# Down adapters' ranks: from split float32r products on every column tile to float32 products on kept activations, in two blocks per half

## The diff under test

The ranks of the down adapter are made as those of gate and up are. For each tile and each of the four sequences of a half there is one float32 product of 16 weight columns with 128 moving columns, read from the unsplit activations, into the sequence's own strip of 32 rows. They are gathered in two blocks per half: tiles 0 to 5 after up of tile 6, and tiles 6 to 10 before down of tile 10. To hold them, the unsplit activations have six buffers in place of two. After the second block ScalarE and VectorE split the 16 rows of each strip, two products with the 0/1 matrix stack them, and ScalarE copies the result to the operand of `down_lora`. In the first half the 0/1 product stands ahead of the second half's first gate; in the second half it stands ahead of the last three products of the last down. GpSimd's and VectorE's splitting of the adapter's weights is gone, and the loops over tiles on TensorE, ScalarE and VectorE are written out.

```diff
 
@@ -89,9 +90,12 @@
         rt = sb("rt", [P, 6, NB, E])
         rs1 = sb("rs1", [P, 8, NB])
         gates = sb("gates", [P, NB, E])
+        cursor[0] = -(-cursor[0] // WHOLE) * WHOLE
+        early_act = cursor[0]
         gated = sb("gated", [P, NB, E, R])
         gh_hi = sb("gh_hi", [P, TOK], F32R)
         gh_lo = sb("gh_lo", [P, TOK], F32R)
+        assert cursor[0] - early_act >= ACTS * H * 4
         early = cursor[0]
         lora1 = sb("lora1", [R1, 2, D])
...
-        ad = sb("ad", [P, 2, HB, G4, R], F32R, at=region + 28 * KB)
         dn_hi = sb("dn_hi", [P, KC, H], F32R, at=region)
         dn_lo = sb("dn_lo", [P, KC, H], F32R, at=region + 8 * KB)
 
         act_hi = sb("act_hi", [P, 2, H], F32R, at=region2 + 16 * KB)
         act_lo = sb("act_lo", [P, 2, H], F32R, at=region2 + 20 * KB)
-        act = sb("act", [P, 2, H], at=region2 + 24 * KB)
+        act = sb("act", [P, ACTS, H], at=early_act)
         silu_g = sb("silu_g", [P, 2, H], at=region2 + 28 * KB)
...
-            def t_select(h, u, bank):
+            def t_select(k, u, bank):
 
                 pe.wait_ge(a_sel, 1)
                 pe.wait_ge(v_zero, 2)
-                pe.wait_ge(a_th, h + 1)
-                pe.wait_ge(v_tl, h + 1)
+                pe.wait_ge(v_z, k + 1)
                 nc.tensor.matmul(ps[:, bank], sel[:, 2 * u], z_hi[:], start=True, stop=False, skip_group_check=True)
...
-            def t_down(q, s, first):
-                n = 2 * q + s
-                pe.wait_ge(a_ah, n + 1)
-                pe.wait_ge(v_al, n + 1)
-                pe.wait_ge(p_ad, n + 1)
-                pe.wait_ge(v_ad, n + 1)
-                for p in range(2):
-                    cols = slice(p * 2 * BT, (p + 1) * 2 * BT)
-                    out = ps[:, TDOWN, cols]
-                    w = ad[:, s, 2 * p:2 * p + 2].rearrange("p b g r -> p (b g r)")
-                    nc.tensor.matmul(out, w, act_hi[:, s, cols], start=(first and p == 0), stop=False,
-                                     skip_group_check=True)
-                    last = nc.tensor.matmul(out, w, act_lo[:, s, cols], start=False, stop=False,
-                                            skip_group_check=True)
-                return last
-
-            def down(q, s, first=False):
+            def t_down(h, tiles):
+                pe.wait_ge(ld_ad, 16 * NB)
+                pe.wait_ge(v_act, NJ * h + tiles[-1] + 1)
+                if h == 1 and tiles[0] == 0:
+                    pe.wait_ge(v_z, 3)
+                for j in tiles:
+                    for b in range(HB):
+                        row, cols = b * 2 * R, slice(b * BT, (b + 1) * BT)
+                        last = nc.tensor.matmul(ps[row:row + R, TDOWN, cols], adr[:, HB * h + b, j],
+                                                act[:, j % ACTS, cols], start=(j == 0), stop=(j == NJ - 1),
+                                                skip_group_check=True, tile_position=(0, row))
+                last.then_inc(s_td, 1)
+
+            def down_part(q, s, o, first=False):
                 n = 2 * q + s
                 pe.wait_ge(a_wd, n + 1)
                 pe.wait_ge(v_wd, n + 1)
+                pe.wait_ge(a_ah, n + 1)
+                pe.wait_ge(v_al, n + 1)
+                return three(ps[:, DOWN + o], wd_hi[:, s, o * P:(o + 1) * P], wd_lo[:, s, o * P:(o + 1) * P],
+                             act_hi[:, s], act_lo[:, s], first, False)
+
+            def down(q, s, first=False):
                 for o in range(KC):
-                    last = three(ps[:, DOWN + o], wd_hi[:, s, o * P:(o + 1) * P], wd_lo[:, s, o * P:(o + 1) * P],
-                                 act_hi[:, s], act_lo[:, s], first, False)
+                    last = down_part(q, s, o, first)
                 last.then_inc(s_d, 1)
 
             def down_lora(h):
                 pe.wait_ge(p_bd, 2 * (h + 1))
-                pe.wait_ge(v_tl, 3 + 2 * h)
+                pe.wait_ge(a_td, h + 1)
                 for o in range(KC):
...
@@ -626,11 +626,13 @@
                     return (n0 + j) // 2, (n0 + j) % 2
 
                 y_ready(4 + h)
+                if h == 1:
...
-                t_down(*at(0), True)
                 down(*at(0), first=True)
                 gate(*at(2), h)
                 if h == 0:
                     pe.wait_ge(a_tg, 2)
                     t_select(1, 1, SPARE)
                 if h == 1:
-                    pe.wait_ge(v_tm, 2)
+                    pe.wait_ge(v_tm, 1)
                     out_three(0, 0, SPARE)
                 up(*at(2), h)
                 if h == 1:
                     out_three(0, 1, SPARE)
-                t_down(*at(1), False)
                 down(*at(1))
                 if h == 1:
                     out_three(0, 2, SPARE)
 
-                with pe.Fori(0, 4) as i:
-                    for k in range(2):
-                        q, s = at(3 + k)
-                        gate(q + i, s, h)
-                        up(q + i, s, h)
-                        q, s = at(2 + k)
-                        t_down(q + i, s, False)
-                        down(q + i, s)
-                if h == 1:
-                    out_three(0, 3, SPARE)
-                t_down(*at(NJ - 1), False).then_inc(s_td, 1)
-                down(*at(NJ - 1))
+                for j in range(3, NJ):
+                    gate(*at(j), h)
+                    up(*at(j), h)
+                    if j == ACTS:
+                        t_down(h, range(ACTS))
+                    down(*at(j - 1))
+                    if h == 1 and j == ACTS:
+                        out_three(0, 3, SPARE)
+                t_down(h, range(ACTS, NJ))
+                if h == 0:
+                    down(*at(NJ - 1))
+                else:
+                    for o in range(KC):
+                        if o == KC - 1:
+                            pe.wait_ge(a_silu, 2 * NJ)
+                            t_select(3, 0, GATE)
+                        last = down_part(*at(NJ - 1), o)
+                    last.then_inc(s_d, 1)
             down_lora(1)
...
-            def z_split(h):
-                bank = (UP, SPARE)[h]
+            def z_split(k):
+                bank = (UP, SPARE, TDOWN, TDOWN)[k]
+                rank_rows = 2 * R if k < 2 else R
                 act_e.wait_ge(v_zero, 2)
-                act_e.wait_ge(s_ta, h + 1)
-                if h == 1:
-                    act_e.wait_ge(s_sel, 2)
+                if k < 2:
+                    act_e.wait_ge(s_ta, k + 1)
+                else:
+                    act_e.wait_ge(s_td, 2 * (k - 1))
+                if k > 0:
+                    act_e.wait_ge(s_sel, (0, 2, 4, 5)[k])
                 for b in range(HB):
-                    rows, cols = slice(b * 2 * R, (b + 1) * 2 * R), slice(b * BT, (b + 1) * BT)
-                    last = nc.scalar.activation(z_hi[rows, cols], ps[rows, bank, cols], ACT.Copy, scale=0.5)
-                last.then_inc(a_th, 1)
+                    rows, cols = slice(b * 2 * R, b * 2 * R + rank_rows), slice(b * BT, (b + 1) * BT)
+                    nc.scalar.activation(z_hi[rows, cols], ps[rows, bank, cols], ACT.Copy, scale=0.5).then_inc(a_z, 1)
+
+            def stacked_down(h, bank):
+                act_e.wait_ge(s_sel, 5 + h)
+                cast(td[:], ps[:, bank]).then_inc(a_td, 1)
 
...
             def act_up(q, s):
                 n = 2 * q + s
                 dve.wait_ge(s_u, n + 1)
                 dve.wait_ge(a_silu, n + 1)
-                if not (isinstance(q, int) and q == 0):
-                    dve.wait_ge(a_ah, n - 1)
-                    dve.wait_ge(v_al, n - 1)
-                TT(act[:, s], silu_g[:, s], ps[:, UP], ALU.mult).then_inc(v_act, 1)
+                h, j = n // NJ, n % NJ
+                if j >= ACTS:
+                    dve.wait_ge(a_ah, n - ACTS + 1)
+                    dve.wait_ge(v_al, n - ACTS + 1)
+                    dve.wait_ge(s_td, 2 * h + 1)
+                elif h == 1:
+                    dve.wait_ge(a_ah, NJ)
+                    dve.wait_ge(v_al, NJ)
+                    dve.wait_ge(s_td, 2)
+                TT(act[:, j % ACTS], silu_g[:, s], ps[:, UP], ALU.mult).then_inc(v_act, 1)
 
             def act_split(q, s):
                 dve.wait_ge(a_ah, 2 * q + s + 1)
                 dve.wait_ge(v_act, 2 * q + s + 1)
-                lo_of(act_lo[:, s], act[:, s], act_hi[:, s]).then_inc(v_al, 1)
+                lo_of(act_lo[:, s], act[:, (2 * q + s) % NJ % ACTS], act_hi[:, s]).then_inc(v_al, 1)
 
             def whole_result(h, c):
                 dve.wait_ge(s_l1[h], c + 1)
                 nc.vector.tensor_copy(y[:, c, half(h)], ps[:, 4 * h + c]).then_inc(v_yf, 1)
...
-            def z_split(h):
-                bank = (UP, SPARE)[h]
-                dve.wait_ge(a_th, h + 1)
+            def z_split(k):
+                bank = (UP, SPARE, TDOWN, TDOWN)[k]
+                rank_rows = 2 * R if k < 2 else R
                 for b in range(HB):
```

(122 more changed lines are left out.)

## The computation

```python
def lora_add(base, inp, A, B):
    Ab = A[layer_idx][lora_indices]
    Bb = B[layer_idx][lora_indices]
    t = jnp.einsum('bri,bni->bnr', Ab, inp)
    return base + jnp.einsum('bor,bnr->bno', Bb, t) * SCALE
gate = lora_add(jnp.einsum('bnh,fh->bnf', x, W_gate), x, A_gate, B_gate)
up = lora_add(jnp.einsum('bnh,fh->bnf', x, W_up), x, A_up, B_up)
act = jax.nn.silu(gate) * up
down = lora_add(jnp.einsum('bnf,hf->bnh', act, W_down), act, A_down, B_down)
```

## The kernel as it stood

| | before |
|---|---|
| time, median of 3 | 296.77 us |
| the profiled execution's own time | 297.74 us |
| its span | 295.9 us |
| granted TensorE clock, mean | 0.996 |
| busy share PE / DVE / ACT / POOL | 97% / 61% / 44% / 24% |
| chain that ended last | PE 97%; DVE, DVE's queue and issue 0% each |
| L541 and L543 (down adapter's ranks), 44 + 44 products | 11.5 us + 11.5 us busy |
| L472 (`t_up`), 64 products | 2.2 us busy |
| L683, one ScalarE cast of 128x512 (act_hi), mean | 0.63 us |

### Profiler output for the unedited kernel

The page is one execution under the profiler, slowest core; times in us unless marked ns, Lnnn a source line. Parts: engine busy times, 40 slices in busy tenths (PEclk is TensorE's granted clock), DMA queues, the critical chain, the costliest instruction groups (busy, mean ns, idle before and its releaser), DMA issues.

```text
span 295.9 us, 4878 instructions
## 1 busy us (share of the span) xinstructions
PE 288.2 (97%) x1463; PEld 238.8 (81%) x1463; DVE 180.2 (61%) x312; ACT 131.4 (44%) x227; POOL 69.6 (24%) x130
## 2 busy tenths in 40 slices
PE   8999999999999999999999999999999999999991
PEld 3698888887888888888888888888888888888890
DVE  5899999879975753345533465856384454332451
ACT  2789878336772433234342245432351443321131
POOL 0201000073007854222201220010656621020000
PEclk9999999999999999999999999999999999999998
DMA  6965232224434233423334332222855332400003
GB/s 161 401 218 167 83 112 66 80 60 126 145 107 158 80 115 142 135 101 118 79 134 140 107 118 62 84 71 78 243 179 176 102 110 96 142 1 0 35 0 144
DMA packets 22214, 34.60 MB, mean 117 GB/s; under 512 B 3700, under 2 KB 12020, under 8 KB 22196
## 3 DMA queue, kind: packets, MB, share of 16 engines
q1 hardware_dynamic: 21092, 34.04, 34.9%
q10 hardware_dynamic: 1104, 0.35, 0.5%
HBM read 32.29 MB, written 2.10 MB: 116 GB/s over the span
## 4 chain that ended last, share of the span: by engine, by line
PE 97%; DVE 0%; DVEq 0%; issue 0%
PE ps L366 26%; PE ps L367 26%; PE ps L368 26%; PE ps L512 3%; PE ps L394 3%; PE ps L377 2%; PE ps L571 2%; PE ps L543 2%; PE ps L541 2%; PE ps L384 1%; PE ps L472 1%; PE ps L562 1%; PE ps L447 1%; PE ps L618 0%; PE ps L592 0%; PE ps L591 0%
## 5 line engine op out<-in xcount | busy, mean ns | idle before, releaser
L366 PE MATMUL ps<-y_hi,wgu_hi 128*128 128x512 f32 x176 | 68.9, 391 | 0.0
L367 PE MATMUL ps<-y_lo,wgu_hi 128*128 128x512 f32 x176 | 68.8, 391 | 0.0
L368 PE MATMUL ps<-y_hi,wgu_lo 128*128 128x512 f32 x176 | 68.5, 389 | 0.0
L1323 POOL CAST ad<-adr 128x64 fp32r<-128x64 f32 (+1 forms) x22 | 8.2, 372 | 173.8 <-PE ps L368 136.5
L1149 DVE TENSOR_TENSOR act<-silu_g,ps 128x512 f32<-128x512 f32 x22 | 15.1, 686 | 55.1 <-PE ps L512 55.0
L683 ACT ACTIVATE act_hi<-act 128x512 fp32r<-128x512 f32 x22 | 13.9, 632 | 62.2 <-DVE act L1149 62.2
L368 PEld LDWEIGHTS ps<-y_hi,wgu_lo 128*128 128x128 f32 x176 | 33.1, 188 | 7.1
L366 PEld LDWEIGHTS ps<-y_hi,wgu_hi 128*128 128x128 f32 x176 | 33.0, 188 | 6.4 <-issue 0.2
L367 PEld LDWEIGHTS ps<-y_lo,wgu_hi 128*128 128x128 f32 x176 | 33.1, 188 | 6.0
L366 PE MATMUL ps<-act_hi,wd_hi 128*128 128x512 f32 x88 | 34.5, 392 | 0.0
L367 PE MATMUL ps<-act_lo,wd_hi 128*128 128x512 f32 x88 | 34.5, 392 | 0.0
(11 more groups left out here) (163 smaller groups left out, 511.9 us busy)
## 6 DMA issues: line engine op xcount, KB each, us to landing
wgu<-wgu_dram SPq DMA_DIRECT2D x22, 512.0 KB, 3.3
blr<-bgu_dram SPq DMA_DIRECT2D x88, 64.0 KB
wd<-wd_dram SPq DMA_DIRECT2D x22, 256.0 KB, 3.6
y<-x_dram SPq DMA_DIRECT2D x4, 512.0 KB, 8.1
out_dram<-y SPq DMA_DIRECT2D x7, 256.0 KB, 3.2
w<-w_dram SPq DMA_DIRECT2D x2, 512.0 KB, 8.1
w_room<-w_dram SPq DMA_DIRECT2D x2, 512.0 KB, 10.0
bdr<-bd_dram SPq DMA_DIRECT2D x8, 128.0 KB
```

The costliest lines, as they stand in the source:

```text
L366: nc.tensor.matmul(out, w_hi, r_hi, start=start, stop=False, skip_group_check=True)
L367: nc.tensor.matmul(out, w_hi, r_lo, start=False, stop=False, skip_group_check=True)
L368: return nc.tensor.matmul(out, w_lo, r_hi, start=False, stop=stop, skip_group_check=True)
L1323: copy(ad[:, s, :, 0], ad_raw(j, h))
```

## Measured

New time over old: 0.9894, so faster.

| | before | after |
|---|---|---|
| time, median of 4 | 296.63 us (295.82 to 296.89) | 293.22 us (292.29 to 293.73) |
| ratio | | 0.9894, 95% interval 0.9867 to 0.9921 |
| the profiled execution: its own time, span | 297.74 us, 295.9 us | 292.29 us, 290.5 us |
| granted TensorE clock | 0.996 | 1.000 |
| down adapter's rank products | 88 records, 23.0 us busy | 176 records, 5.6 us busy |

The kernel is faster by 3.4 us. The forecast was 5.8 us (291.0 us), and the time lies above the range given.

A forecast was written before the change was run, and what follows sets the result against it. TensorE's issue time was taken to bound the kernel, busy 97% of the span. The terms -10.6 + 3.4 + 0.9 + 0.5 gave -5.8 us, so 291.0 us, with a range of 289.9 to 292.5 us.

The forecast's parts named there:

- The main cause of the gain: On TensorE, four rank products per tile are removed, 0.48 us a tile, 10.6 us for 22 tiles.
- the price of the strip products: On TensorE, 88 float32 products at 34 ns, 3.0 us, plus 0.4 us for four switches: 3.4 us added.
- The cost of changing kind: On TensorE, some 0.1 us for the switch of kind at each block, 0.4 us for four.
- The overlap of the strips: On TensorE, float32 products on strips overlap and start 34 ns apart, as read from the block of 32 in `t_up`.
- The pace for 16 weight columns: On TensorE, strip products of 16 weight columns were taken to run at the same pace as those of 32.
- The slower kernel of 312 us: Strip products on TensorE don't overlap, 0.28 us each, 24.6 us in place of 3.4; chance of a slower kernel 0.03.
- The four 0/1 products: On TensorE, four 0/1 products of 512 columns add 0.9 us.
- The new wait at the end: At the end, a ScalarE copy of some 0.6 us has only three products over it; 0.5 us estimated lost.
- the half boundary: Between the halves, the whole down of a tile, 2.7 us, covers the split, so no new wait.
- The written-out loops: Writing out the loops should cost nothing, since the straight stretches show no gaps.

## Looking back

### Why the forecast missed, and what the time is made of

**The main cause of the gain** is that 88 float32r rank products, each 0.12 us of TensorE's time, gave way to cheaper strips: 10.6 us out, 7.8 us in. With those products left out in 16 of 22 tiles of the kernel before, and nothing put in, TensorE's stretch from the second `t_up` to the last group of `td,a` products fell by 7.7 us, which is 0.48 us a tile. That step was right: TensorE bounds the kernel, and its issue time is paid in full.

**The step that failed** was the price of the strip products. Each is a float32 product of 16 weight columns with 128 moving columns on one of four 32-row strips of a bank; 88 of them stand in four blocks. The prediction read "x32" in the row of `t_up`, which makes the ranks of gate and up in the same way, as 32 calls of the code. So it forecast 34 ns for each new call and 0.1 us for each block, 3.4 us in all. But such a call leaves two records: `t_up` has 16 calls for 32 records, and the blocks of 24 and 20 new calls stand in the trace as x48 and x40. They cost 1.62 and 1.41 us, 6.1 us in all, 2.7 us more than forecast. Of these, 1.8 us are the calls (88 at 54 ns in place of 34) and 0.9 us the fixed cost of four blocks (0.32 us each in place of 0.1). With 72 of the 88 calls left out the kernel took 289.05 us against 293.22 us, 4.2 us less. In that stretch of its trace it took 3.3 us less while two gates waited 0.7 us longer, so the 72 calls were worth 4.0 us, 55 ns each, where 34 ns a call would have given 2.4 us. The kernel before alone could have shown it: the code calls `t_up`'s matmul 32 times in all, and the trace holds 64 records; the count of 64 products in the table of the kernel before is one of records.

A page of the Trainium skill bears on this price. "FP8 and Floating Point Precision", section "TensorE Precision Notes", has true FP32 as four passes through the array. The trace agrees: four calls on four strips side by side, eight records of 27 ns, take 0.22 us, and four times the 0.057 us of 128 columns at the pace of a float32r product (0.228 us for 512) is 0.23 us. By that rule 22 tiles would be 22 x 0.228 = 5.0 us before the switches, an estimate.

**The cost of changing kind** was forecast at 0.1 us a block and is 0.32 us, so 1.3 us for four blocks within the 6.1. It is what blocks of 8, 40 and 48 records leave (0.54, 1.41 and 1.62 us) when each record is taken at 27 ns. With the same strip products in 22 blocks, one ahead of each tile's down, the kernel took 298.09 us, against 293.22 us with four blocks and 296.42 us for the kernel before beside it. A block of one tile costs 0.54 us, and the products that it replaces 0.48 us. "TensorEngine Tiling (Array Packing)" of the Trainium skill, section "Key Properties", says that a change of tiling mode drains TensorE; the trace agrees in so far as each block has such a fixed cost. The kind of number changes there too. And about 0.1 us of the 0.32, the delay of the second float32r product behind a block (0.33 us after the first in place of 0.23), needs neither change: behind float32 transposes that use the whole array it is 0.32 us (56.84 and 57.16 us in the kernel before), and behind a gate's plain wait for ScalarE 0.31 us (209.79 and 210.10 us in the kernel after). For the other 0.2 us no run here tells the two apart.

**The overlap of the strips** was judged rightly. The records of the strip products last 0.27 us each and start 26 ns apart on average (47 x 0.026 + 0.27 = 1.50 us for 48). They start in fours, within 20 ns, and the next four come some 0.1 us later. The router's float32 products use the whole width of the array, 32 calls for 64 records, in the kernel before:

```profile
11.71 7.58 PE L394 MATMUL ps<-aw,y 128*128 128x136 f32 x64
```

They start 0.116 us apart for 136 moving columns, 0.109 us for 128: four times as much. The pace for 16 weight columns in place of 32 was judged rightly too, since `t_up` has the same 26 ns (31 x 0.026 + 0.27 = 1.08 us for 32). The slower kernel of 312 us, strips one after the other, didn't come. Its price was wrong as well: 0.28 us is how long a record lasts and not how far neighbours start apart. From the router's row it would be 176 x 0.109 = 19 us for the strip products, an estimate.

**The four 0/1 products** cost 0.23 us each, 0.9 us, as forecast.

**The new wait at the end** was forecast at 0.5 us and is 0.34 us: the splits follow each other strip by strip and are covered; ScalarE's copy of the stacked ranks (`td`) holds the adapter's last product up by 0.26 us, and the eight products there run 0.08 us longer. There was none at the half boundary, as forecast.

**The written-out loops** were held to cost nothing, and in that stretch they do: with the loops written out alone in the kernel before, it took 209.41 us against 209.40 us.

**The sum**, in that stretch: -10.56 + 6.06 + 0.92 + 0.34, and +0.35 us where a gate waited for ScalarE behind a late load, +0.16 us around the gate behind `t_up` (from the `tu,bl` pair ahead to the gate's second product it is 1.83 us against 1.67 us), is -2.7 us. The traces show -2.6 us; 0.1 us isn't placed. So against the 5.8 us forecast the stretch fell short by 3.2 us, of which 2.7 us are the strips; the two gate waits, which the forecast put at nothing, are 0.5 us.

The median fell by 3.4 us, with an interval of 2.3 to 3.9 us, and so came nearer to the forecast than that stretch did. The rest lies in how executions of the kernel before end. Of its 18 runs beside the experiments eight took 294.9 to 296.0 us. Of the ten above them, four have a longer span, 294.9 to 295.8 us where the other fourteen runs have 293.1 to 294.0; the profiled execution with its wait of 4.8 us for the last stores (295.9 us) looks like these. The other six have a time that is 3.2 to 3.6 us above their span, where all others have 1.8 to 2.1 us. The four runs of the kernel after show neither (spans of 290.5 to 291.9 us, the time 1.8 us above). The median spans are 293.4 and 291.4 us, 2.0 us apart. So the new way of making the ranks is worth 2.0 to 2.6 us of the 3.4.

The last 1 us stays open. It may be chance, and it may go with the written-out loops: with them alone in the kernel before the median was 1.1 us lower (295.28 against 296.42 us), and none of the ten runs was of either longer kind. But the kernel without 16 tiles' rank products kept its loops, and none of its four runs was either.

### What to carry to other kernels

Before a price is taken from a row's count, count the calls in the code: a float32 matmul stands twice in this trace (`t_up`, the new blocks and the router all show it), and price per call and price per record then differ by two. Work that makes TensorE change its kind and back pays a fixed 0.32 us for each block here, beside what its records cost, so such products should be gathered, even if that takes more buffers. And where two medians differ by a few microseconds, compare the traces from mark to mark around the change, so that head and tail don't count.

### What the runs showed of the hardware that wasn't expected

- A float32 product of 128 moving columns on a quarter-wide strip costs 54 ns of TensorE's time when it alternates over four strips (27 ns for each of its two records), though each record lasts 0.27 us; a block of them costs 0.32 us more, whether it has 8 or 48 records.
- The time of the kernel before falls in two groups on one chip, around 295.4 us and around 297 us, and the upper one holds two kinds: a span that is some 2 us longer, or 1.4 us more outside the span. In the one traced execution with such a span the difference was the landing of the last stores. Its granted clock was 1.00 up to the last product and 0.58 only in the idle end (from 293.0 us), so its lower mean of 0.996 isn't the cause. The other five kernels showed one group each.
